# Weight quantisation dealt anew over steps 3 to 7 of a gated-memory attention and FP4 feed-forward kernel

## The diff under test

`WEIGHTS_AT` gives, for each step, how many parts of the quantisation stand before and behind `hidden_gradient`. Steps 3 to 7 get new numbers, of the same sum. The squares on ACT get new places to match: `square_weights(1)` moves from the end of step 3 to step 4 behind `hidden_columns`, number 2 from the end of step 4 to the end of step 5, number 3 from the head of step 6 to its end, and number 4 from the middle of step 7 to its end. `updates_forward(0)` moves on DVE from the start of step 5 to step 4 directly behind `slope_part`, and `updates_forward(1)` from behind the loop to behind `output_gradient(8)`. On ACT, `momentum_forward(1)` moves in step 8 from behind the copy of the transposed `dp` to behind the copy of the transposed hidden values. The high parts of the combination weights, four and four at the ends of steps 2 and 3, become two, three and three at the ends of steps 1, 2 and 3; the low parts stay four and four at steps 2 and 3. PE's and POOL's lists are the same in both.

```diff
+        HIGH_COMBINED_AT = {1: (0, 2), 2: (2, 5), 3: (5, H)}
         COMBINED_AT = {2: (0, H // 2), 3: (H // 2, H)}
...
-        WEIGHTS_AT = {1: (4, 0), 2: (2, 2), 3: (3, 2), 4: (5, 3), 5: (3, 1), 6: (3, 4), 7: (2, 4)}
+        WEIGHTS_AT = {1: (4, 0), 2: (2, 2), 3: (3, 0), 4: (2, 3), 5: (2, 3), 6: (3, 4), 7: (3, 7)}
...
-        SQUARED_LATE = {1: 0, 3: 1, 4: 2}
+        SQUARED_AT_END = {1: 0, 5: 2, 6: 3, 7: 4}
...
-                if n == 6:
-                    square_weights(3)
+                if n == 4:
+                    square_weights(1)
...
-                if n == N0 - 1:
-                    square_weights(4)
...
-                if n in COMBINED_AT:
-                    combine_high(*COMBINED_AT[n])
+                if n in HIGH_COMBINED_AT:
+                    combine_high(*HIGH_COMBINED_AT[n])
...
                 nc.scalar.activation(turned[:, :], b_T[:, :], ACT.Copy).then_inc(act_a1T, 1)
+                if r == 0:
+                    momentum_forward(1)
...
                 nc.scalar.activation(turned[:, :], b_T[:, :], ACT.Copy).then_inc(act_dpT, 1)
-                if r == 0:
-                    momentum_forward(1)
...
-                if n == PRE + 1:
-                    updates_forward(0)
...
+                if n == PRE:
+                    updates_forward(0)
                 if n not in COMBINED_AT:
                     go(weights, behind_dh)
...
-            updates_forward(1)
...
                 if r == 0:
+                    updates_forward(1)
                     go(weights)
                     dve.wait_ge(act_mid, 4)
```

More of the change, by code:

```diff
@@ L668, in _ @@
                 if n == 1:
-                    square_weights(SQUARED_LATE[n])
+                    square_weights(SQUARED_AT_END[n])
                 if n < EARLY:
@@ L674, in _ @@
                     weighted_keys(n + 1, 0)
-                if n > 1 and n in SQUARED_LATE:
-                    square_weights(SQUARED_LATE[n])
-                if n in COMBINED_AT:
-                    combine_high(*COMBINED_AT[n])
+                if n > 1 and n in SQUARED_AT_END:
+                    square_weights(SQUARED_AT_END[n])
+                if n in HIGH_COMBINED_AT:
+                    combine_high(*HIGH_COMBINED_AT[n])
                 if n == PRE:
```

## What the kernel has to compute

```
kv = rmsnorm(seq, g) @ w_kv ; keys, values = split(kv)
grads = grad( sum(mean((silu(k @ w0) @ w1 - v)**2) * lr) )   # for each chunk and head
momentum = scan(mom_gate, -grads) ; updates = scan(1 - decay, momentum)
x = q @ (w0 + updates0) ; vals = silu(x) @ (w1 + updates1)
out = (rmsnorm(vals) * (mh_gamma + 1) * gate) @ w_combine
x = layernorm(seq + out)
```

```
scale = max(|block|) / 6 ; q = nearest_grid(|x| / scale) * sign(x) * scale
y = fp4(silu(fp4(x) @ fp4(w_gate).T) * (fp4(x) @ fp4(w_up).T)) @ fp4(w_down).T
x = layernorm(x + y)
```

## The kernel as it stood

| | |
|---|---|
| time, median of 3 runs | 281.92 us (281.78 to 282.21) |
| the profiled execution, its own time | 281.9 us |
| its span, slowest core | 280.1 us (cores: 278.5 to 280.1) |
| PE busy | 96% of the span |
| DVE busy | 77% |
| ACT busy | 52% |
| POOL busy | 28% |
| granted TensorE clock, by core | 0.997 to 1.000 of full speed |
| chain that ended last | PE 70%, DVE 16%, issue 5%, ACT 3%, DMA 2% |

### Profiler output for the unedited kernel

How to read it: one execution, slowest core, us unless ns; L and a number is a source line. 1 busy time by engine, 2 the same in 40 slices (tenths; PEclk the granted TensorE clock), 3 DMA queues, 4 the chain that set the end, 5 groups by cost and what they waited for, 6 DMA issues and landing times.

```text
span 280.1 us, 5531 instructions; the slowest of 8 cores (278.5 to 280.1 us)
## 1 busy us (share of the span) xinstructions
PE 268.7 (96%) x2098; PEld 238.1 (85%) x2098; DVE 216.8 (77%) x474; ACT 144.6 (52%) x349; POOL 79.5 (28%) x114
## 2 busy tenths in 40 slices
PE   7799999999899999899999999999999999899993
PEld 7689899999699999889999898989899996776772
DVE  0568996869987785794929989498976989899991
ACT  3687488887846651735262444527344341535432
POOL 4430110110211001052716515273352535320113
PEclk9999999999999999999999999999999999999999
DMA  6849912000000000000000000000000000000002
GB/s 124 205 111 290 325 45 77 0 0 2 0 2 0 2 4 0 2 0 2 0 2 0 2 1 2 0 2 0 2 1 2 1 2 0 2 0 0 1 2 75
DMA packets 8250, 9.04 MB, mean 32 GB/s; under 512 B 1888, under 2 KB 6688, under 8 KB 8224
## 3 DMA queue, kind: packets, MB, share of 16 engines
q1 hardware_dynamic: 8224, 8.69, 11.3%
HBM read 8.17 MB, written 0.52 MB: 31 GB/s over the span
## 4 chain that ended last, share of the span: by engine, by line
PE 70%; DVE 16%; issue 5%; ACT 3%; DMA 2%; POOL 1%; SPq 0%; POOLq 0%; DVEq 0%; ACTq 0%
PE bank L1311 14%; PE bank L1377 8%; PE bank L1344 8%; PE bank L1398 5%; PE bank L1410 5%; PE bank L1327 4%; PE bank L1356 4%; PE bank L1350 4%; PE bank L1447 4%; PE bank L1435 3%; PE bank L1421 3%; DVE U L1039 2%; DMA W<-L_attn_w_kv 2%; PE bank L1464 2%; DVE mom L1023 2%
## 5 line engine op out<-in xcount | busy, mean ns | idle before, releaser
L427 POOL TENSOR_TENSOR W<-U,w 128x512 f32<-128x512 f32 x32 | 41.0, 1281 | 33.7 <-DVE U L1039 33.7
L1039 DVE SCALAR_TENSOR_TENSOR U<-U,gates,mom 128x256 f32<-128x256 f32 x64 | 32.8, 552 | 0.0
L1311 PE MATMUL bank<-wkv_high,cur_high 128*128 128x512 f32 x64 | 28.1, 439 | 1.1 <-DVE wkv_low L817 0.5
L401 POOL CAST cur_high<-yT 128x256 fp32r<-128x256 f32 x10 | 5.4, 541 | 79.3 <-PE bank L1311 55.4
L1023 DVE SCALAR_TENSOR_TENSOR mom<-mom,gates,bank 128x256 f32<-128x256 f32 x64 | 27.6, 472 | 0.4 <-PE bank L1447 0.4
L1311 PE MATMUL bank<-wkv_high,cur_low 128*128 128x512 f32 x64 | 25.3, 395 | 0.0
L1311 PE MATMUL bank<-wkv_low,cur_high 128*128 128x512 f32 x64 | 25.2, 395 | 0.0
L1064 DVE SCALAR_TENSOR_TENSOR dh<-dsl,bank 128x512 f32<-128x512 f32 x12 | 8.2, 686 | 18.3 <-PE bank L1356 18.3
L1464 PE MATMUL bank<-wgu,raw_gate 128*128 128x320 f32 (+1 forms) x64 | 20.6, 464 | 0.6 <-ACT raw_gate L589 0.6
L409 POOL TENSOR_TENSOR vrs<-vss,neghalf 128x4 f32<-128x4 f32 x8 | 8.7, 1086 | 40.6 <-DVE vss L912 40.6
L574 ACT ACTIVATE W<-kk,token_weight 128x128 f32<-128x128 f32 x64 | 20.1, 389 | 0.0
(11 more groups left out here) (199 smaller groups left out, 675.9 us busy)
## 6 DMA issues: line engine op xcount, KB each, us to landing
W<-L_attn_w_kv SPq DMA_DIRECT2D x2, 512.0 KB, 7.3
mom<-L_attn_w_combine SPq DMA_DIRECT2D x1, 1024.0 KB, 13.0
wq<-L_attn_w_q SPq DMA_DIRECT2D x1, 1024.0 KB, 14.2
raw_down<-L_ffn_w_down SPq DMA_DIRECT2D x1, 704.0 KB, 10.7
raw_gate<-L_ffn_w_gate SPq DMA_DIRECT2D x1, 640.0 KB, 8.2
raw_up<-L_ffn_w_up SPq DMA_DIRECT2D x1, 640.0 KB, 8.6
W<-L_attn_w_kv SPq DMA_DIRECT2D x2, 256.0 KB, 6.2
wgu<-window SPq DMA_DIRECT2D x1, 512.0 KB, 5.5
```

Source lines behind the costliest of these rows:

```text
L427: nc.gpsimd.tensor_tensor(W_v[:, h:h + 2, c, :], u, w01[:, None, :].broadcast_to([P, 2, 2 * DH]), ALU.add).then_inc(pool_W, 1)
L1039: nc.vector.scalar_tensor_tensor(out=u_new, in0=u_old, scalar=gates_v[:, H + h, chunk:chunk + 1], in1=mom_v[:, h, :], op0=ALU.mult, op1=AL ...
L1311: ins = mm(dst[:, :], cur_v[load % 2][x][:, k, :], w[y][:, k, c0:c0 + GW], start=(k == 0 and j == 0), stop=(stop and k == KD - 1 and j == ...
```

## Forecast, written ahead of the run

PE was taken as the bound, busy 268.7 of 280.1 us. From 281.9 us, - 1.61 (copies) + 0.48 (step 2) - 0.11 (step 4) + 0 (step 6) = - 1.24 gave 280.7 us, range 280.1 to 281.5.

## On the chip

About level: a run takes 0.49% less time than it did.

The changed kernel takes 280.69 us (median of 5 runs), the kernel before 281.92 us in the runs beside it. The ratio is 0.9951, with a 95% interval of 0.9935 to 0.9966: faster by about half a per cent, 1.23 us where 1.24 were forecast. (In one of the five runs the cores of one die ran at a lower granted clock and it took 321 us; the ratio leaves it out.) The profiled execution took 281.01 us, its slowest core is core 1, with a span of 279.2 us.

A forecast was written before the change was run, and what follows sets the result against it.

The forecast's parts named there:

- The copies of group 0, - 1.61: Step 5: DVE's copies of the sums come early enough that PE no longer waits for them, gaining 1.61 us.
- Step 2, + 0.48: Two combination weight copies at the end of ACT's step 1 delay `turned` and PE's prediction, losing 0.48 us.
- Step 4, - 0.11: With one copy and a square gone from ACT's step 3 end, PE's prediction is no longer late: 0.11 us gained.
- Step 6, 0: Three passes ahead of `wq`, whose pair takes about 1.3 us without POOL: `output_gradient(6)` in time, no loss.
- the trace's own duration: Rival in step 6: the `wq` passes take 1.95 us as before, PE loses 0.35, time 281.0 us; chance 0.20.
- Steps 6 to 8, 0: Later parts have more room on ACT and DVE, so nothing is gained or lost there: 0 us.
- 1 us and more in hand: Step 7: everything ends with at least this room, since DVE has no copies of sums there any more.
- A wait that only changes its owner: Rival in step 5: PE waits for ACT's weighted keys, gain shrinks by 0.59, around 281.3 us; chance 0.08.
- The late landing of the combination weights: Slower rival: ACT's first two copies wait for the DMA ahead of `turned` in step 2, 283.0 us; chance 0.06.

The follow-up runs named there:

- run 2: The kernel before with only DVE's copies of the sums of group 0 moved directly behind the slope part of step 4: 280.79 us, ratio 0.9955.
- Run 3: The changed kernel with DVE's copies of the sums of group 0 back at the start of step 5, new dealing kept: 280.74 us, ratio 0.9949.
- run 1: The changed kernel with the combination weights' high parts back at four and four at the ends of steps 2 and 3: 280.26 us, ratio 0.9935.
- run 4: The changed kernel with four copies of the combination weights at the end of step 1, then two and two: 281.66 us, ratio 0.9988.
- run 5: The changed kernel with the two wq scaling passes ahead of the quantisation passes of step 5, beside POOL's work: 280.79 us, ratio 0.9949.
- run 8: The changed kernel with the copies of the sums of group 1 back at their old places on ACT and DVE: 281.0 us, ratio 0.9956.
- run 6: The changed kernel with two further DVE passes of 128 x 512 between the quantisation passes of step 5 and wq: 281.72 us, ratio 0.9988.
- the seventh: The changed kernel with high parts at four and four and ACT's group 0 copies behind the hidden values' copy of step 5: 280.39 us, ratio 0.9932.

## Review

### Why the prediction was right, and where a margin was off

The traces show that the terms of the sum had the right mechanism and size. One of them was put down to two moves where one did it, and one margin was too generous. That the device times agree with the forecast to 0.01 us is luck: the interval of the ratio is 0.9 us wide.

- **The copies of group 0, - 1.61.** Right in mechanism and size. The copies start at 73.07 with 1.65 us of idle time ahead of them, where 1.6 was worked out, and PE's sums follow after 0.44. What was to come next, `dp` of step 5, starts at 76.51 and ends at 77.19, 0.73 before PE's transposes at 77.92 (0.8 forecast). Runs 2 and 3 show that either part of the change takes the wait away. Run 3 adds what I hadn't said: with the new dealing the copies would be in time at their old place too.
- **Step 2, + 0.48.** Measured 0.39 + 0.10. Runs 1 and 4 confirm it from both sides: on the mean of the cores 0.48 less with no copy there and 0.80 more with four.
- **Step 4, - 0.11.** The prediction went from 1.16 to 1.05 us, and the size was right. The term was put down to a copy and a square that left the end of step 3; run 1, with the copy back and the gain kept, shows that the square alone gives it.
- **Step 6, 0.** `wq` took 1.41, forecast 1.4, in passes of 0.75 each, and `dp` was 0.35 in hand, where about 0.3 were forecast. The estimate from the passes of 256 and 512 columns held, and run 5 shows that the 2.03 us of the kernel before came from POOL. The 1.21 us of POOL's cast, which I took as the other half of that clash, came from the quantisation product; it is the subtraction behind it that met `wq`. Had I taken the trace's own duration I would have said 281.0.
- **Steps 6 to 8, 0.** Right in sum. Square 3 ends 0.34 us before `turned` of step 7 is due, forecast 0.35. But "1 us and more in hand" at the end of step 7 was too generous: 0.69 us were left ahead of `output_gradient(8)`, and run 8 shows that the two copies, 1.2 us of DVE, do reach PE from there, by 0.1 us. This is the margin that I had mis-sized; it carried none of the sum.
- **The rivals.** A wait that only changes its owner (ACT's weighted keys) didn't come: the weight load in question was put down to the last thing that ended before it, not to what it needed. The late landing of the combination weights didn't come either: the first copy started straight behind the weighted keys. A late landing wasn't tried in any run.

### What to carry to other kernels

When an engine waits for a copy, look first at what stands in front of the copy in its engine's list, and then at who needs the engine next: moving one line gave 1.29 us of the stretch, and the change without the early copies on ACT 1.72 (run 1). The change as it was gave 1.24, since it also put ACT's work ahead of a copy that PE soon needs. A duration from the trace holds for the company that it was measured in; if the change moves the neighbour away, take the duration from passes that ran alone. And what a place costs depends on the room in front of the instruction that PE needs next. At the end of step 1, where ACT had 0.4 us in hand, the first two copies cost 0.48 us and the next two 0.80. At the ends of steps 2 and 3 four each cost nothing in run 1, where the square no longer stands with those of step 3.

### What the runs showed of the hardware

- A 128 x 1024 VectorE pass with a scalar takes 0.75 us alone. Two took 2.03 and 2.08 us beside GpSimd's instructions on SBUF, and 1.41 without them, and GpSimd's subtraction took 1.06 beside them in place of 0.73.
- The same holds for other pairs: GpSimd's cast took 1.21 in place of 0.40 when it started level with a VectorE product of 128 x 768 (the kernel before), and a VectorE scaling of 128 x 44 took 0.77 in place of 0.27 when it started level with GpSimd's subtraction (run 6).
- A matmul group whose stationary operand (`turned`) is ready only 0.05 or 0.06 us before the start costs 0.10 us beyond any wait: 1.15 or 1.16 in place of 1.05 for eight of 128 x 128. It is so in step 2 of the runs with copies ahead of `turned`, in step 4 of the kernel before and of run 2, and in step 5 of all runs but the seventh.
